# Neighbour attention and scans of a two-layer block: four of nine subtractions moved to GpSimd, weighing moved behind the next tile's logits, and a repeated stretch of idle matmuls left out

**Profile.** One profiled execution on the slowest core, in us unless ns is written; L12 is line 12 of the kernel. 1 busy time (PEld: TensorE's weight loads), 2 busy tenths in 40 slices (PEclk: granted clock), 3 DMA queues, 4 the chain that ended last, 5 costly groups with the idle time before them and its releaser, 6 DMA issues. The chain is left out here.

```text
span 35588.0 us, 346039 instructions
## 1 busy us (share of the span) xinstructions
PE 20983.0 (59%) x102224; PEld 12364.4 (35%) x102224; DVE 24800.1 (70%) x31079; ACT 11479.6 (32%) x29480; POOL 2314.2 (7%) x1687
## 2 busy tenths in 40 slices
PE   1013141221313122130899999988888888999999
PEld 0012020211202021120655555533333335565555
DVE  6999898999989899998433333389999983111111
ACT  2242424324242332413622222233333344222222
POOL 0000010100001010000300000000000002000000
PEclk6555565555556555555999999989999999999999
DMA  2242333334233332423311111111111112000000
GB/s 84 97 109 100 112 100 107 104 104 108 101 114 96 109 103 103 109 99 99 105 36 36 35 35 36 36 37 36 36 36 36 36 50 69 23 23 23 23 23 23
DMA packets 1991306, 2449.17 MB, mean 69 GB/s; under 512 B 616272, under 2 KB 1405776, under 8 KB 1990480
## 3 DMA queue, kind: packets, MB, share of 16 engines
q1 hardware_dynamic: 1987984, 2441.01, 23.1%
q10 hardware_dynamic: 2496, 0.01, 0.0%
HBM read 1309.23 MB, written 1131.44 MB: 69 GB/s over the span
## 5 line engine op out<-in xcount | busy, mean ns | idle before, releaser
L1262 PE MATMUL psum<-idle_work 128*128 128x512 bf16 (+2 forms) x26412 | 7387.9, 341 | 0.0
L1281 PE MATMUL psum<-scan_y,rnn_vt 128*128 128x16 f32 x32764 | 6492.7, 274 | 104.9 <-ACT scan_y L1317 104.9
L1281 PEld LDWEIGHTS psum<-scan_y,rnn_vt 128*128 128x128 f32 x32764 | 4992.5, 191 | 4464.8 <-ACT scan_y L1317 3935.8
L1317 ACT ACTIVATE scan_y<-psum 128x16 f32<-128x16 f32 x16384 | 2998.8, 183 | 8600.8 <-PE psum L1281 8271.8
L1188 DVE COPY scan_cols<-psum 128x512 f32<-128x512 f32 x512 | 354.1, 692 | 7380.9 <-PE psum L1238 7380.9
L413 PE MATMUL psum<-ident,q_tile 128*128 128x128 f32 x1024 | 192.8, 351 | 5803.4 <-ACT q_tile L385 5803.4
L895 DVE COPY_PREDICATED places<-mask,places 128x2048 int16<-128x2048 int16 (+11 forms) x1448 | 3081.8, 2160 | 729.0 <-ACT kept L960 639.5
L960 ACT ACTIVATE kept<-places 128x2048 int16<-128x2048 int16 (+11 forms) x1448 | 2471.3, 1714 | 3351.5 <-DVE places L898 3339.1
L564 PE MATMUL psum<-rank_tile,ident 128*128 128x512 f32 x512 | 380.8, 835 | 4532.3 <-ACT rank_tile L535 4532.3
L874 DVE TENSOR_TENSOR keys<-keys 128x2048 f32<-128x2048 f32 (+10 forms) x1432 | 3041.4, 2124 | 0.0
L898 DVE COPY_PREDICATED places<-mask,kept 128x2048 int16<-128x2048 int16 (+11 forms) x1448 | 3032.1, 2143 | 0.3
(11 more groups left out here) (187 smaller groups left out, 30705.2 us busy)
## 6 DMA issues: line engine op xcount, KB each, us to landing
swap_masks<-mask SPq DMA_DIRECT2D x304, 512.0 KB, 2.6
mask<-swap_masks SPq DMA_DIRECT2D x304, 512.0 KB, 3.3
scan_x<-x_mixed SPq DMA_DIRECT2D x512, 256.0 KB
normed_tile<-normed SPq DMA_DIRECT2D x128, 640.0 KB, 6.3
swap_masks<-mask SPq DMA_DIRECT2D x152, 448.0 KB, 2.5
mask<-swap_masks SPq DMA_DIRECT2D x152, 448.0 KB, 3.1
x_tile<-in_x_dram SPq DMA_DIRECT2D x128, 512.0 KB, 5.3
dist_band<-dist_tile SPq DMA_DIRECT2D x128, 512.0 KB, 4.6
```

The lines of the kernel that those rows point to most:

```text
L1262: pe.matmul(c.bank[7][:, 0:columns], c.idle_work[:, 0:P], c.idle_work[:, 0:columns], start=True, stop=True)
L1281: pe.matmul(c.bank[u][:, columns(k)], vt, y, start=False, stop=True, skip_group_check=True).then_inc(s["pre_ready"], 1)
L1317: act.activation(c.scan_y[u][:, e], c.bank[u][:, e], ACT.Sigmoid).then_inc(s["y_ready"], 1)
```

**Starting point.**

| | before |
|---|---|
| median time | 35602.92 us (35591.81 to 35603.67, 3 runs) |
| profiled execution: time, span | 35590.13 us, 35588.0 us |
| VectorE (DVE) busy | 24800.1 us, 70% |
| TensorE (PE) busy | 20983.0 us, 59% |
| ScalarE (ACT) busy | 11479.6 us, 32% |
| GpSimd (POOL) busy | 2314.2 us, 7% |

**Computes.**

```python
def _L1_conv_ref(x, Wq, Wk, Wv, h_emb, w_emb):      # x: 8 x 64 x 128 x 128, 8 groups of channels
    x_pad = jnp.pad(x, ((0, 0), (0, 0), (1, 1), (1, 1)))
    q, kf, vf = _gconv1x1(x, Wq), _gconv1x1(x_pad, Wk), _gconv1x1(x_pad, Wv)
    kp, vp = _unfold(kf), _unfold(vf)                # the 9 taps of a 3x3 window, last axis
    ...                                              # emb from h_emb and w_emb
    logits = q[..., None] * (kp + emb[None])
    attn = jax.nn.softmax(logits, axis=-1)           # over the 9 taps
    return jnp.sum(attn * vp, axis=-1)

def _ffn_ref(x, W, V, gamma, beta):                  # x: 64 x 2048 x 128; once in each layer
    Wx = batch_norm(jnp.einsum('bti,hi->bth', x, W)) * gamma + beta
    step = lambda yt, wx_t: jax.nn.sigmoid(wx_t + yt @ V.T)
    ...                                              # a scan over the 2048 steps
```

**Modification.** In the neighbour stage VectorE subtracts the maximum from taps 0 to 4 alone, in two instructions of three and two taps. GpSimd subtracts it from taps 5 to 8, one instruction for each, once VectorE has begun the logits of the next tile. VectorE's order becomes: logits of tile n, weigh tile n-1, maximum and subtraction of tile n, finish tile n-1. ScalarE takes the exponentials of GpSimd's taps one by one, after the copies of the next keys. TensorE's order becomes: keys of tile n+1, sum of the exponentials of n-1, queries of n+1, sum of the weighted values of n-1, values of n+1. In the scans the 16 idle matmuls at the head of a block are left out; that step gets the two that ordinary steps have.

```diff
@@ -1095,7 +1095,7 @@
 CHUNKS = N // STEPS_IN
 STATS_RING = 4
 TURN_OUT_AT, BIAS_AT, TURN_IN_AT, PROJECT_AT = (1, 3, 5, 7), (9, 11, 21, 23), (13, 15, 17, 19), (25, 27, 29, 31)
-WARM_UP, WARM_AGAIN = 20, 16
+WARM_UP = 20
 
 
 def scan(nc, c, src, dst, normed, layer):
@@ -1281,10 +1281,7 @@
                     pe.matmul(c.bank[u][:, columns(k)], vt, y, start=False, stop=True,
                               skip_group_check=True).then_inc(s["pre_ready"], 1)
 
-                    if k == 0 and q == 0 and not first:
-                        for _ in range(WARM_AGAIN):
-                            idle_work(512)
-                    elif k in TURN_OUT_AT and not first:
+                    if k in TURN_OUT_AT and not first:
                         r = TURN_OUT_AT.index(k)
                         turn_out(n - 1, 1 - u, r, r == RUN - 1)
                         idle_work(384)
@@ -1322,6 +1319,8 @@
 TILE_ROWS = 8
 PIXELS = TILE_ROWS * L
 TAPS = 9
+BY_POOL = 5
+EXPS = 2 + TAPS - BY_POOL
 CHANNELS = 8
 GROUPS = D // CHANNELS
 
@@ -1359,6 +1358,7 @@
     halo = TILE_ROWS + 2
     pieces = [(kind, r0, min(4, halo - r0)) for kind in (1, 2) for r0 in range(0, halo, 4)]
     steps_front, steps_back = TAPS + 4, 3 + 4
+    by_vector = (slice(0, 3), slice(3, BY_POOL))
 
     def over_all(eng, body):
 
@@ -1418,61 +1418,103 @@
 
         @block.tensor
         def _(pe):
-            def products(n, u, arrived):
-
-                tile = c.normed_tile[u]
+            def keys_or_values(n, u, kind):
+                for i, (of, r0, rows) in enumerate(pieces):
+                    if of == kind:
+                        pe.wait_ge(s["kv_copied"], n * len(pieces) + i + 1)
+                        last = pe.matmul(c.bank[4 + i % 2][:, 0:rows * L], c.conv_w[:, kind, :], c.normed_tile[u][:, r0:r0 + rows, :],
+                                         start=True, stop=True).then_inc(s["kv"], 1)
+
+            def keys(n, u, arrived):
                 pe.wait_ge(s["conv_in"][u], arrived)
-                for i, (kind, r0, rows) in enumerate(pieces):
-                    pe.wait_ge(s["kv_copied"], n * len(pieces) + i + 1)
-                    pe.matmul(c.bank[4 + i % 2][:, 0:rows * L], c.conv_w[:, kind, :], tile[:, r0:r0 + rows, :],
-                              start=True, stop=True).then_inc(s["kv"], 1)
+                keys_or_values(n, u, 1)
+
+            def queries(n, u):
                 pe.wait_ge(s["logits_done"], n + 1)
                 for h in range(2):
-                    last = pe.matmul(c.bank[h][:, :], c.conv_w[:, 0, :], tile[:, 1 + 4 * h:5 + 4 * h, :], start=True, stop=True)
-                last.then_inc(s["kqv_done"], 1)
-
-            def sums(n, u):
-                pe.wait_ge(s["exp_done"], 3 * n + 3)
+                    last = pe.matmul(c.bank[h][:, :], c.conv_w[:, 0, :], c.normed_tile[u][:, 1 + 4 * h:5 + 4 * h, :],
+                                     start=True, stop=True)
+                last.then_inc(s["q_done"], 1)
+
+            def values(n, u):
+                keys_or_values(n, u, 2)
+                pe.wait_ge(s["kv"], (n + 1) * len(pieces))
+                pe.sem_inc(s["kqv_done"], 1)
+
+            def tap_sum(bank, tile):
+                for h in range(2):
+                    e = slice(512 * h, 512 * (h + 1))
+                    for j in range(TAPS):
+                        last = pe.matmul(c.bank[bank + h][:, :], c.ident[:, :], tile[:, j, e], start=(j == 0), stop=(j == TAPS - 1))
+                return last
+
+            def sum_exps(n, u):
+                pe.wait_ge(s["exp_done"], EXPS * n + EXPS)
                 pe.wait_ge(s["divided"], n + 1)
-                for bank, tile, done in ((2, c.taps[u], "exp_summed"), (6, c.weighted, "value_summed")):
-                    if bank == 6:
-                        pe.wait_ge(s["weighted"], n + 1)
-                    for h in range(2):
-                        e = slice(512 * h, 512 * (h + 1))
-                        for j in range(TAPS):
-                            last = pe.matmul(c.bank[bank + h][:, :], c.ident[:, :], tile[:, j, e], start=(j == 0), stop=(j == TAPS - 1))
-                    last.then_inc(s[done], 1)
+                tap_sum(2, c.taps[u]).then_inc(s["exp_summed"], 1)
+
+            def sum_values(n):
+                pe.wait_ge(s["weighted"], n + 1)
+                tap_sum(6, c.weighted).then_inc(s["value_summed"], 1)
 
             def body(pe, i, n, odd=0):
                 peeled = isinstance(n, int)
-                if not (peeled and n == 0):
-                    sums(n - 1, 1 - odd)
-                if not (peeled and n == total - 1):
-
-                    first = peeled and n == 0
-                    products(n + 1, 1 - odd, 16 if first else (i + 2) * 16)
+                first, final = peeled and n == 0, peeled and n == total - 1
+                if not final:
+                    keys(n + 1, 1 - odd, 16 if first else (i + 2) * 16)
+                if not first:
+                    sum_exps(n - 1, 1 - odd)
+                if not final:
+                    queries(n + 1, 1 - odd)
+                if not first:
+                    sum_values(n - 1)
+                if not final:
+                    values(n + 1, 1 - odd)
 
             pe.wait_ge(c.conv_w_in, 16 * 2 * GROUPS * (3 + 3 * 4))
-            products(0, 0, 16)
+            keys(0, 0, 16)
+            queries(0, 0)
+            values(0, 0)
             over_all(pe, body)
-            sums(total - 1, 1)
+            sum_exps(total - 1, 1)
+            sum_values(total - 1)
+
+        @block.gpsimd
+        def _(pool):
+            def below_max(n, u):
+
+                pool.wait_ge(s["logits_begun"], n + 2)
+                for j in range(BY_POOL, TAPS):
+                    pool.tensor_tensor(c.taps[u][:, j, :], c.taps[u][:, j, :], c.tap_max[:, :], ALU.subtract).then_inc(s["pool_shifted"], 1)
+
+            with pool.Fori(0, total // 2) as i:
+                for u in range(2):
+                    below_max(i * 2 + u, u)
 
         @block.scalar
         def _(act):
-            def copies(n, u):
+            def copies(n, u, of):
                 for i, (kind, r0, rows) in enumerate(pieces):
+                    if kind != of:
+                        continue
                     tile = (c.k_tile if kind == 1 else c.v_tile)[u]
-                    if i == 0:
-                        act.wait_ge(s["tiles_used"], n + 1)
+                    if r0 == 0 and (kind == 2 or isinstance(n, int)):
+                        act.wait_ge(s["v_used"], n + 1)
+                    if r0 == 0 and kind == 1 and not (isinstance(n, int) and n == 0):
+                        act.wait_ge(s["logits_done"], n)
                     act.wait_ge(s["kv"], n * len(pieces) + i + 1)
                     act.activation(tile[:, r0:r0 + rows, 1:1 + L], c.bank[4 + i % 2][:, 0:rows * L].rearrange("p (r l) -> p r l", l=L),
                                    ACT.Copy).then_inc(s["kv_copied"], 1)
 
             def exps(n, u):
-                for part in range(3):
-                    e = slice(3 * part, 3 * part + 3)
-                    act.wait_ge(s["shifted"], n * 3 + part + 1)
+                for part, e in enumerate(by_vector):
+                    act.wait_ge(s["shifted"], n * 2 + part + 1)
                     act.activation(c.taps[u][:, e, :], c.taps[u][:, e, :], ACT.Exp).then_inc(s["exp_done"], 1)
+
+            def exps_of_pool(n, u):
+                for m, j in enumerate(range(BY_POOL, TAPS)):
+                    act.wait_ge(s["pool_shifted"], n * (TAPS - BY_POOL) + m + 1)
+                    act.activation(c.taps[u][:, j, :], c.taps[u][:, j, :], ACT.Exp).then_inc(s["exp_done"], 1)
 
             def guess(n):
 
@@ -1482,14 +1524,20 @@
                 act.activation(c.guess[:, :], c.guess[:, :], ACT.Exp, scale=-1.0).then_inc(s["guessed"], 1)
 
             def body(act, i, n, odd=0):
-                if not (isinstance(n, int) and n == 0):
+                first, final = isinstance(n, int) and n == 0, isinstance(n, int) and n == total - 1
+                if not final:
+                    copies(n + 1, 1 - odd, 1)
+                if not first:
+                    exps_of_pool(n - 1, 1 - odd)
                     guess(n - 1)
-                if not (isinstance(n, int) and n == total - 1):
-                    copies(n + 1, 1 - odd)
                 exps(n, odd)
-
-            copies(0, 0)
+                if not final:
+                    copies(n + 1, 1 - odd, 2)
+
+            for kind in (1, 2):
+                copies(0, 0, kind)
             over_all(act, body)
+            exps_of_pool(total - 1, 1)
             guess(total - 1)
 
         @block.vector
@@ -1513,35 +1561,41 @@
 
                 dve.wait_ge(s["value_summed"], n + 1)
                 dve.wait_ge(s["kv_copied"], (n + 1) * len(pieces) + 2)
-                for i in range(3):
+                for i, exped in enumerate((1, 3, EXPS)):
                     e = slice(3 * i, 3 * i + 3)
```

(32 more changed lines are left out.)

**Estimate beforehand.** The prediction took VectorE as the neighbour stage's limit before and a chain through GpSimd after, 49.4 us a tile. 35600 us plus 230 for that stage minus 50 for the scans made 35780 us, between 35400 and 36050.

**Effect.**

| | before | after |
|---|---|---|
| median time | 35603.29 us (35591.81 to 35609.21, 4 runs) | 35297.42 us (35295.69 to 35300.51, 4 runs) |
| profiled execution's span | 35588.0 us | 35298.7 us |
| VectorE busy | 24800.1 us | 24250.0 us |
| TensorE busy | 20983.0 us | 20363.6 us |
| GpSimd busy | 2314.2 us | 3438.9 us |

The account below looks back on a forecast made before the run.

Parts of the forecast that it names:

- the step that failed: Second scan, head of a block: the 16 idle matmuls delay nothing, so leaving them out returns nothing there.
- ScalarE's late end: Second scan: 5.4 us pass from the matmuls' start to the next step, and ScalarE ends last by 1.84 us.
- the sum: Whole kernel: 35600 us, plus 230 for the neighbour stage, minus 50 for the scans, makes 35780 us.
- up to 190 us in the first scan: First scan, block heads: leaving out the matmuls may return up to 3 us each, 63 times; 50 us gained was counted.
- one chain from one tile's logits to the next: Neighbour stage: 39.9 us plus 9.5 us of GpSimd's subtractions in series, 49.4 us a tile.
- The base: Neighbour stage before the change: 47.6 us a tile, from 21 tiles in 1000 us.
- The strongest rival: Neighbour stage: GpSimd 1.5 us a tap, gaining 216 us; scans return 190 us; about 35190 us. Faster had chance 0.28.

**Why the prediction was wrong.**

**The main cause.** The kernel became 306 us faster (35603 to 35297 us) although the stage that the change is mostly about became 290 us slower, because the second scan lost 434 us, most of them to something that had nothing to do with what the change computes. Before, each branch back to the head of ScalarE's loop over blocks in the second scan was followed by a new fetch of the loop's code: 3.24 us to the first instruction, 2.00 us more to the first sigmoid, five packets of 8192 bytes in each block. The changed neighbour stage puts 23 more ScalarE instructions ahead of that loop, and at its new place the loop is not fetched again. That the place decides is shown by the kernel before with nothing but 24 long-fulfilled ScalarE waits put ahead of the second scan's loop: 35362 us, ratio 0.9935 [0.9918, 0.9951], the second scan 249 us shorter and its stall gone. With 512 such instructions the stall was back (one run, 35641 us). That the 23 did the same in the changed kernel is inferred from this: no run brought the stall back there.

Of the 434 us, 299 are the stalls themselves (61 blocks at 4.91 us), 129 the steps behind them, some 20 in each block, which ran slower at a lower granted clock (0.91 in the 20 us behind one stall, 1.00 later in the block), and 6 the 16 matmuls in the two blocks that did not stall. The two parts of the change depend on each other here: without the stall the matmuls cost 185 us of this scan, 2.92 us a block; with it, leaving them out costs 78 us more.

**Which places stall is not settled.** The changed kernel with its loop moved to exactly 256 instructions beyond the old place had no stall; the kernel before with it moved by 512 had. The Trainium skill, "Runtime: NRT & Kernel Launch", section "Instruction fetch mechanics", says that a taken branch whose target is not in the two pages of code at hand waits for a fetch. The trace agrees on the stall itself: 3.24 and 2.00 us after the branch, with instruction packets beside it. The same section of the Trainium skill has pages of 16 KB, 256 instructions each, from which one would estimate that places 256 apart are alike. The run at 256 speaks against that, though the code ahead of the loop was not the same, and in the block read from the trace a single packet of 8192 bytes came in the middle.

**The second scan: the step that failed.** The prediction said that the 16 matmuls delay nothing there, because ScalarE ends 1.84 us after them, and gave nothing back for that scan. The first half was right: with the matmuls alone left out, the second scan kept its stall and took 78 us more (5986.4 in place of 5908.5 us), since TensorE idled 4.66 us at the first step of a block in place of 1.84, and the steps behind it ran slower. The failing step was to take ScalarE's late end, 5.4 us from the start of the matmuls to the next step, as a fixed price of the block. It was an "issue" wait (idle time for which the profile shows no cause) on ScalarE's sequencer at the loop's branch, the first scan ran the same loop without it, and the instruction queue showed the packets. A wait that only one of two equal loops has is unlikely to belong to the work, and a change of code ahead of the loop could remove it. No term of the sum and no rival spoke of that: the sum had 50 us for both scans, and they gave 618 us.

**The first scan: right cause, cautious size.** The prediction gave the matmuls up to 190 us in the first scan and counted 50 us for both. They cost 184 us: 63 blocks at 2.92 us (3.59 us at that step against 0.67), and with the matmuls alone left out that scan fell from 5658.5 to 5474.3 us. TensorE idles a little now, 991.74 us busy of 1000, but the granted clock stayed at 1.00 (2.4 GHz).

**The neighbour stage: right.** The prediction held that GpSimd's subtractions stand in one chain from one tile's logits to the next, and that this takes 49.4 us a tile where VectorE's work alone would take 42 us. Measured: 49.1 us. GpSimd took 2362 ns a tap, 9.3 us for four as timed in one tile, where 9.5 us had been assumed. That the total is so near is in part luck: in that tile the sum of the exponentials took 17.6 us where 18.7 had been assumed, and the end of the division 3.6 where 2.9 had been. The base was read too long: 47.6 us from counting 21 tiles in 1000 us, where the mean tile took 46.8 us. So the loss was 2.3 us a tile and not 1.8, 290 us and not 230. VectorE fell from 951 to 822 us busy of 1000 and waited 7.1 us a tile for the weighted sum. With two taps on GpSimd in place of four, the kernel took 34686 us (one run) and the tile fell to 44.4 us, by twice GpSimd's price of a tap, although VectorE got 2.1 us of work back: the chain set the time, not VectorE. In the Trainium skill, "GPSIMD Engine Reference", section 3.1, GpSimd's two-input price is 1.96 times VectorE's; here it was 2362 to 1225 ns, 1.93 times, so the trace agrees.

**The other side.** The strongest rival that the prediction named, 1.5 us a tap on GpSimd with the scans' full 190 us back, gave 35190 us. That is nearer the result than the forecast, but by luck: a tap took 2.36 us, the stage lost 290 us where the rival had it gain 216, and the scans gave 618 us where it allowed 190.

**What to carry to other kernels.**

When one of two equal loops is slower, look at the sequencer before the arithmetic: an "issue" wait once in each round, right behind the loop's branch, with instruction packets in the DMA queues, was here code being fetched again, and it came and went with unrelated code ahead of the loop. To judge such a change, measure its parts alone and once with the loop moved by some idle instructions. And work moved to a slower engine is only free if it does not stand in the chain that closes on itself in each tile: here a tap costs VectorE 1.1 us, but GpSimd 2.4 us of the chain. How much is moved matters: four taps made the tile longer than before (49.1 against 46.8 us), two made it shorter (44.4 us).

**What the hardware showed that was not expected.**

A loop of 258 ScalarE instructions was fetched again in every one of its rounds (5 packets of 8192 bytes, 5.2 us of stall) at its first place and with 512 instructions more ahead of it, and ran without a stall with 24 more, and in the changed kernel with the loop 9 (two taps on GpSimd), 23, 128, 255, 256, 511 or 1023 instructions on; from 30000 to 34600 us at most six instruction packets stand in any of those runs.

TensorE idling 4.66 us at the first step of a block, with the matmuls alone left out, lowered the granted clock more than idling 1.84 us did: in the 20 us behind one such step it was 0.55 against 0.91, and 1.00 later in the block in both. The second scan took 78 us more in all. With neither stall nor matmuls the mean granted clock of that scan was 1.00 from 31000 to 32000 us; in the kernel before it was 0.94.
